# Flamingo block with a routed feed-forward: lower part of the second weights on VectorE, two full temporaries of hidden rows, bias added to the row ahead of the down projection

## What was changed

The subtraction that makes the lower part of W2 (`split2`) moves from GpSimd to VectorE. In an expert's steps 0 to 2 it stands behind the subtraction for W1; in step 3 it stands behind the second pair of hidden units. `hid` grows from two slots of 512 columns to two slots of 640, so that units of five blocks have two slots as the others have, and ScalarE's wait for such a unit goes one unit further back. In `result`, VectorE first adds the scaled bias to the row and then, when the down projection of the block is done, the scaled PSUM result; before, it added bias to the PSUM result in a temporary `yo`, and then the scaled temporary to the row. TensorE's wait before an expert's first down projection is on `y_ready` in place of `y_added`.

```diff
--- before.py
+++ after.py
@@ -272,9 +272,8 @@
         xr = [B(f"xr{i}", [P, NB, ROW]) for i in range(2)]
         hB = B("hB", [P, D])
         hBT = [[B(f"hBT{p}{i}", [P, DC, CAP], F32R) for i in "hl"] for p in range(2)]
-        hid = B("hid", [P, 2 * 512])
+        hid = B("hid", [P, 2 * CAP])
         hidT = [[B(f"hidT{p}{i}", [P, UNITS, CAP], F32R) for i in "hl"] for p in range(2)]
-        yo = B("yo", [P, D])
         b2b = B("b2b", [P, D])
         oacc = [acc[0][:, :], acc[1][:, :], sc[0][:, 0, :], sc[0][:, 1, :], tp[1][:, :]]
         up = sc[1]
@@ -359,7 +358,7 @@
         hid_hi = sem("hid_hi")
         hid_ready = sem("hid_ready")
         down_full = sem("down_full")
-        y_added = sem("y_added")
+        y_based = sem("y_based")
         y_ready = sem("y_ready")
         y_scattered = sem("y_scattered")
@@ -398,7 +397,7 @@
         def hid_of(j, k):
-            return hid[:, (j % 2) * 512:(j % 2) * 512 + k * P] if k < NB else hid[:, 0:CAP]
+            return hid[:, (j % 2) * CAP:(j % 2) * CAP + k * P]
         def for_each_size(eng, n, work):
@@ -652,14 +651,6 @@
-            def split2(i, hi):
-
-                pool.wait_ge(w2_hi, hi)
-                stand_alone(pool)
-                pool.tensor_tensor(W2[i][1][:, :, :], raw2[i][:, :, :], W2[i][0][:, :, :].bitcast(F32),
-                                   ALU.subtract).then_inc(w2_ready, 1)
-
-            split2(0, 1)
             pool.wait_ge(phase_b, 1)
             with pool.Fori(0, NE // 2) as it:
                 for odd in range(2):
@@ -667,15 +658,12 @@
                     n, first = blocks_of(pool, e), blocks_before(pool, e)
                     def scatter(b):
-                        pool.wait_ge(y_ready, first + (b + 1))
+                        pool.wait_ge(y_ready, beyond(first + (b + 1)))
                         stand_alone(pool)
                         pool.indirect_dma_start(
                             out_flat, bass.IndirectOffsetOnAxis(ap=xr[odd][:, b, C_TOK:C_TOK + 1].bitcast(I32), axis=0),
                             xr[odd][:, b, 0:D], None, bounds_check=TOK - 1, oob_is_err=False).then_inc(y_scattered, 16)
-                    for fq in range(FQ):
-                        unless_last(pool, it, odd == 1 and fq == FQ - 1,
-                                    lambda: split2((fq + 1) % 2, e * FQ + (fq + 2)))
                     for b in range(NB):
                         per_block(pool, n, b, scatter)
             pool.wait_ge(y_scattered, blocks_before(pool, 0, NE) * 16 + LAST_ROWS)
@@ -855,7 +843,7 @@
             def hidden(first_unit, j, k, col, alone):
                 u = first_unit + j
-                wait(act, hid_ready, u if alone or k == NB else u - 1)
+                wait(act, hid_ready, u if alone else u - 1)
                 for h in range(parts_of(k)):
                     dst = hid_of(j, k)
                     if k == NB:
@@ -925,7 +913,7 @@
         @block.vector
         def _(dve):
-            begin_at_one(dve, y_added)
+            begin_at_one(dve, y_ready)
             done = [0]
             def small(ins):
@@ -1239,8 +1227,16 @@
                 dve.tensor_tensor(hidT[par][1][:, j, 0:k * P], hid_of(j, k), hi.bitcast(F32),
                                   ALU.subtract).then_inc(hid_ready, 1)
+            def split2(i, hi):
+
+                dve.wait_ge(w2_hi, hi)
+                stand_alone(dve)
+                dve.tensor_tensor(W2[i][1][:, :, :], raw2[i][:, :, :], W2[i][0][:, :, :].bitcast(F32),
+                                  ALU.subtract).then_inc(w2_ready, 1)
+
             split1(0, 1)
             split1(1, 2)
+            split2(0, 1)
             dve.wait_ge(phase_b, 1)
             n0 = blocks_of(dve, 0)
             for j in range(NB):
@@ -1269,13 +1265,12 @@
                         def result(b):
+                            r, scale = xr[odd][:, b, 0:D], xr[odd][:, b, C_SCALE:C_SCALE + 1]
+                            dve.wait_ge(b2_loaded, e * 16 + 16)
+                            dve.scalar_tensor_tensor(r, b2b[:, :], scale, r, ALU.mult, ALU.add).then_inc(y_based, 1)
+                            dve.wait_ge(y_based, first + (b + 1))
                             dve.wait_ge(down_full, first + (b + 1))
-                            dve.wait_ge(b2_loaded, e * 16 + 16)
-                            wait(dve, y_ready, first + b)
-                            dve.tensor_tensor(yo[:, :], oacc[b], b2b[:, :], ALU.add).then_inc(y_added, 1)
-                            dve.wait_ge(y_added, beyond(first + (b + 1)))
-                            dve.scalar_tensor_tensor(xr[odd][:, b, 0:D], yo[:, :], xr[odd][:, b, C_SCALE:C_SCALE + 1],
-                                                     xr[odd][:, b, 0:D], ALU.mult, ALU.add).then_inc(y_ready, 1)
+                            dve.scalar_tensor_tensor(r, oacc[b], scale, r, ALU.mult, ALU.add).then_inc(y_ready, 1)
                         def if_block(j):
                             if j is not None:
@@ -1286,11 +1281,15 @@
                         units((0, 1))
                         if_block(at[0])
                         unless_last(dve, it, odd == 1 and fq >= 2, lambda: split1(fq % 2, nth + 3))
+                        if fq < FQ - 1:
+                            split2((fq + 1) % 2, nth + 2)
                         if_block(at[1])
                         if fq == FQ - 1:
                             for b in range(NB):
                                 per_block(dve, n, b, result)
                         units((2, 3))
+                        if fq == FQ - 1:
+                            unless_last(dve, it, odd == 1, lambda: split2((fq + 1) % 2, nth + 2))
                         if_block(at[2])
@@ -1593,7 +1592,7 @@
                         def down(b):
                             if fq == 0:
-                                pe.wait_ge(y_added, beyond(first))
+                                pe.wait_ge(y_ready, beyond(first))
                             for j in range(UNITS):
                                 last = three(oacc[b], hidT[fq % 2], W2[fq % 2],
                                              lambda z: z[:, j, b * P:(b + 1) * P], lambda z: z[:, j, :],
```

## The computation

```python
h   = layernorm(x)                                # x: 4096 tokens x 512
e   = argmax(softmax(h @ gate_w.T + gate_b))      # one of 8 experts
buf[e, pos] = h                                   # at most 640 rows for each expert
hdn  = relu(einsum("ecd,edf->ecf", buf, w1) + b1) # 512 -> 2048
eout = einsum("ecf,efd->ecd", hdn, w2) + b2       # 2048 -> 512
out  = x + tanh(g_ffn) * eout[e, pos] * top_prob  # scattered back to the tokens
```

## The kernel as it stood

| | before |
|---|---|
| time, median of 3 runs | 1270.52 us (1267.97 to 1270.58) |
| time of the profiled execution | 1270.41 us |
| its span | 1268.7 us |
| TensorE matmul (PE) | 1129.5 us, 89% |
| VectorE (DVE) | 660.7 us, 52% |
| ScalarE (ACT) | 519.4 us, 41% |
| GpSimd (POOL) | 475.4 us, 37% |

### Its profile

How to read it: one execution, slowest core, us unless ns; L and a number is a source line. 1 busy time by engine, 2 the same in 40 slices (tenths; PEclk the granted TensorE clock), 3 DMA queues, 4 the chain that set the end, 5 groups by cost and what they waited for, 6 DMA issues and landing times.

```text
span 1268.7 us, 21221 instructions
## 1 busy us (share of the span) xinstructions
PE 1129.5 (89%) x6864; PEld 1022.2 (81%) x6865; DVE 660.7 (52%) x1188; ACT 519.4 (41%) x795; POOL 475.4 (37%) x429
## 2 busy tenths in 40 slices
PE   6879999999999988469988799988899999987885
PEld 5679999999999987348877689877799889976774
DVE  5667777778777854323264513364423362253552
ACT  3455566655566642224235223325224323223331
POOL 2155666666666663401233211143211132131342
PEclk9989999999999997669999889999899999998898
DMA  9901212211122211052435242164231242224330
GB/s 320 379 7 51 84 74 83 94 68 67 63 83 73 73 41 40 33 193 68 135 102 195 102 152 68 69 211 151 84 121 69 68 156 84 98 92 160 137 123 16
DMA packets 66652, 136.03 MB, mean 107 GB/s; under 512 B 4165, under 2 KB 4433, under 8 KB 66445
## 3 DMA queue, kind: packets, MB, share of 16 engines
q1 hardware_dynamic: 60677, 120.03, 27.4%
q0 software_dynamic: 4720, 12.83, 2.7%
q10 hardware_dynamic: 1048, 0.45, 0.1%
HBM read 101.51 MB, written 34.49 MB: 107 GB/s over the span
## 4 chain that ended last, share of the span: by engine, by line
PE 81%; issue 7%; DVE 5%; ACT 3%; DMA 2%; POOL 2%; SPq 0%; DVEq 0%; ACTq 0%; POOLq 0%
PE sc L1362 12%; PE sc L1364 12%; PE sc L1363 12%; PE acc L1362 11%; PE acc L1363 11%; PE acc L1364 11%; PE tp L1384 3%; PE sc L1404 1%; DMA raw_w<-in_L_xattn_out_w_dram 1%; PE tp L1419 1%; PE tp L1545 1%; PE tp L1453 1%; ACT ctxTh L777 1%; PE tp L1364 1%; PE tp L1363 1%
## 5 line engine op out<-in xcount | busy, mean ns | idle before, releaser
L866 ACT ACTIVATE hid<-sc,b1T 128x320 f32<-128x320 f32 (+2 forms) x176 | 91.9, 523 | 402.6 <-PE sc L1364 345.7
L659 POOL TENSOR_TENSOR W20l<-raw_w,W20h 128x2048 fp32r<-128x2048 f32 x16 | 76.8, 4800 | 258.7 <-ACT W20h L838 258.7
L659 POOL TENSOR_TENSOR W21l<-raw_w,W21h 128x2048 fp32r<-128x2048 f32 x16 | 76.7, 4791 | 249.5 <-ACT W21h L838 249.5
L1237 DVE CAST hidT1h<-hid 128x256 fp32r<-128x256 f32 (+2 forms) x64 | 32.5, 508 | 207.5 <-ACT hid L866 204.8
L583 POOL TENSOR_TENSOR s<-s,mx 128x1232 f32<-128x1232 f32 x32 | 72.3, 2263 | 41.2 <-DVE mx L1058 41.0
L1362 PE MATMUL sc<-hBT0l,W11h 128*128 128x320 f32 (+2 forms) x192 | 65.7, 342 | 22.2 <-issue 22.2
L1237 DVE CAST hidT0h<-hid 128x256 fp32r<-128x256 f32 (+2 forms) x64 | 27.6, 432 | 109.3 <-ACT hid L866 107.1
L592 POOL TENSOR_TENSOR s<-s,rden 128x1232 f32<-128x1232 f32 x32 | 72.1, 2253 | 28.6 <-DVE rden L1107 28.6
L1362 PE MATMUL acc<-xnTl,WqTh 128*128 128x256 f32 x256 | 74.8, 292 | 3.3 <-DVE xnTl L1115 3.3
L1362 PE MATMUL sc<-hBT0l,W10h 128*128 128x320 f32 (+2 forms) x192 | 65.2, 339 | 12.4 <-issue 10.9
L1364 PE MATMUL acc<-xnTh,WqTh 128*128 128x256 f32 x256 | 72.3, 283 | 0.0
(11 more groups left out here) (242 smaller groups left out, 3732.2 us busy)
## 6 DMA issues: line engine op xcount, KB each, us to landing
raw_w<-in_L_ffn_w_dram SPq DMA_DIRECT2D x64, 1024.0 KB, 5.1
dispatched_rows<-row SPq DMA_DIRECT2D x1, 10320.0 KB, 41.2
xr<-dispatched_rows SPq DMA_DIRECT2D x7, 1290.0 KB, 8.2
x_in<-in_x_dram SPq DMA_DIRECT2D x16, 512.0 KB, 4.7
row<-in_x_dram SPq DMA_DIRECT2D x16, 512.0 KB, 3.6
out_dram<-row SPq DMA_DIRECT2D x16, 512.0 KB, 2.8
raw_w<-in_L_xattn_Wkv_w_dram SPq DMA_DIRECT2D x2, 1024.0 KB, 13.3
b2b<-in_L_ffn_b_dram SPq DMA_DIRECT2D x8, 256.0 KB, 4.0
```

What stands on the lines that cost most here:

```text
L659: pool.tensor_tensor(W2[i][1][:, :, :], raw2[i][:, :, :], W2[i][0][:, :, :].bitcast(F32), ALU.subtract).then_inc(w2_ready, 1)
L866: act.activation(dst, up_out(j, k, h), ACT.Relu, bias=b1T[:, bass.ds(col + j, 1)]).then_inc(hid_made, 2 // parts_of(k))
L1237: dve.tensor_copy(hi, hid_of(j, k)).then_inc(hid_hi, 1)
```

## On the chip

Run time went up by 0.98%.

| | before | after |
|---|---|---|
| time, median | 1266.71 us (16 runs) | 1278.46 us (16 runs) |
| ratio, 95% interval | | 1.0098 (1.0076 to 1.0119) |
| span of the profiled execution | 1268.7 us | 1269.8 us |
| first expert matmul to the last one, in the trace | 702.7 us | 708.4 us |
| last matmul to the end | 10.5 us | 9.5 us |

The kernel became slower by 1%. The two profiled executions lie only 1.1 us apart. The trace of after had an attention stage 3.5 us shorter (its first expert matmul is at 551.9 us, before at 555.4), which is taken for chance: in the eight kernels traced for this document that matmul lies anywhere from 550.4 to 558.0 us. The traced execution of after took 1271.53 us, 7 us less than its kernel's median, and that of before 1270.41 us, 4 us more than its own. So the traces are compared over the expert stage, and the size of the effect is taken from the timed runs.

The account below looks back on a forecast made before the run. TensorE was taken to set the end from 575 us on. Savings of 4 us (lower hidden parts), 3 us (hidden rows), 2 us (its own sequencer) and 0.7 us (the end) made about 10 us, so 1261 us, between 1252 and 1268.

Parts of the forecast that it names:

- the 39.3 us of issue: TensorE's waits on its own sequencer in the expert stage, mostly where experts change; 2 us of them were to go.
- the 2 us: Part of TensorE's 39.3 us on its own sequencer, where a held result sat ahead of a hidden unit; counted as gain.
- what the move does on VectorE: Expert stage: some 30 subtractions of 2.3 us add about 70 us to VectorE; holds by GpSimd's 4.8 us subtraction go.
- the waits for data: TensorE's waits in the expert stage: 3 of 9.6 us for ScalarE's hidden rows, 4 of 4.3 us for lower parts go.
- The 0.7 us forecast for the end: At the very end, one instruction follows the last matmul instead of two, 0.7 us less.
- the other side: In two-block experts the 2.3 us subtraction delays hidden units about half a microsecond in some 16 steps: 1274 us; slower 0.07.

## Review

### Why the prediction was wrong

The forecast was 10 us less than the 1270.52 us that three runs had given, so 1261 us. Over 16 runs each, the kernel before took 1266.71 us and the changed one 1278.46, 12 us more (ratio 1.0098, 1.0076 to 1.0119).

**The main cause.** The change asks for the rows of the next expert earlier, just as TensorE jumps to the next turn of the expert loop and waits for code, and both use the same DMA engines. With the subtraction off GpSimd nothing holds VectorE's `result`, the scatters leave 5.5 us earlier, and behind them the rows (1290 KB) are asked for 7 us earlier (722.93 us against 729.99 us; against TensorE's stop at the turn 5.3 us earlier). With the DMA engines busy the jump cost 8.64 us instead of 5.29, and 8.55 instead of 5.92 at the other turn of this kind. In the eight kernels traced, these two turns took 5.3 to 6.3 us where the DMA engines moved 8 to 91 GB/s in them, and 8.4 to 9.2 us where they moved 182 to 265. From before to after the three turns of the loop grew by 6.3 us in all, and without them the expert stage was no longer than before (684.0 against 684.5 us). That is about half of the 12 us; the rest is seen in no trace. With one such transfer added to the kernel before, a copy that nothing reads, these two turns took 8.41 us each and the kernel 1280.21 us, 1.0122 of before (1.0097 to 1.0146): adding the cause alone makes a loss.

The raw W2 loads move too: VectorE ends its subtraction 2.2 us behind the one for W1, where GpSimd ended some 4.5 us behind it. With the rows and the W2 loads both held until the first hidden unit of the next step was out, and the changed kernel otherwise as it was, it took 1264.19 us, 0.9988 of before (0.9970 to 1.0007). So the loss goes with when these loads leave; VectorE's longer work shows no cost in the traces, in which the stage without the turns is as long as before. How much of the loss belongs to which load is not shown (see what stays open).

That TensorE waits for code at the turn is a reading. In the gap of before, the hidden rows that it needs were there 2.19 us into 5.29, and it waited on for nothing that the profile shows, while packets of the instruction queues came in. In the longer gap of after the first of these packets came later, 4.5 us into it against 1.4. The Trainium skill, page Runtime: NRT & Kernel Launch, section Instruction fetch mechanics, says that a branch out of the window of code at hand forces a DMA fetch of the target before the engine goes on. The trace agrees: the instruction queues carry packets in the gaps, which last 5.29 us with little other traffic. That data on its way makes it longer, to 8.64 us, the runs show and that section doesn't say.

**The step that failed: the 39.3 us of issue.** They were read as TensorE's own time, mostly where experts change, of which 2 us would go with the held result. They hang on what else the DMA engines carry at that moment: the largest group went to 49.4 us. And the 2 us were not there to be had: with the result no longer held and the rows kept out of the gap, the two turns took 5.40 and 5.64 us, against 5.29 and 5.92 before. The prediction saw that results come earlier, and didn't ask what they set free.

**Right: what the move does on VectorE.** It was said that GpSimd's subtraction also held VectorE up, and that 2.3 us of VectorE's own would cost less than these holds. The scalar_tensor_tensor went from 1.70 us on the mean to 0.75, and the longest from 4.4 us to the same 0.75. The Trainium skill, page SBUF — State Buffer, section SBUF: two separate sides, says that VectorE and GpSimd share a pair of ports as an exclusive lock for the whole instruction, also where a VectorE instruction has two inputs in SBUF and GpSimd's reads from it. The trace agrees: with GpSimd's subtraction running from 717.40 to 722.21 us, the addition with an input in PSUM took 0.68 us, and the scalar_tensor_tensor behind it, with both tensors in SBUF, 4.38.

**Right in size, but no gain: the waits for data.** Forecast were 7 us less of waits for hidden rows and their lower parts. They did shrink, from 14.4 us in all (9.6, 4.3 and 0.5) to 7.1 (6.2 and 0.9). But TensorE's gaps in the experts did not: from 59.8 us in all to 67.1 after. With the rows and W2 loads held they were 58.8 us, only 1 us less, as the waits called issue were 49.5 us there against 45.3 before. Why these took the place isn't shown for each; at the one turn followed here, the wait for data lay under the wait for code. With the two full temporaries and the bias ahead alone, and the subtraction left on GpSimd, the kernel took 0.9992 of before (0.9963 to 1.0020). The 0.7 us forecast for the end came: from the last matmul on it took 9.5 us in place of 10.5.

**Wrong: the other side.** The named way to a slower kernel was VectorE's longer work delaying the hidden units. The waits for VectorE and ScalarE shrank, and the loss went away with VectorE's work unchanged, by holding loads alone. That this way's 1274 us lies near the measured time is luck.

**Why 12 us, when the two traces differ by 5.7 us in the expert stage.** This isn't shown. Both traced executions have a mean granted clock of 0.942. The timed runs of after have a lower one than those of before, 0.940 against 0.947, and within a kernel the runs with a lower clock are the longer ones: 5 and 8 us for each 0.01 in two sets of runs of before, 9 us in those of after. By these slopes the 0.007 goes with 4 to 6 us. That doesn't say which comes first: the granted clock falls inside the gap (0.50 from 731.0 to 732.2 us, ahead of TensorE's return at 732.35), so longer gaps by themselves lower the mean. Behind the gap TensorE ran at the lower of the two clocks (0.50 granted, 1.2 against 2.4 GHz; a matmul of 320 columns took 0.47 us in place of 0.31) in both kernels, for some 5.2 us before and 5.4 after. No timed run but the traced one has a trace.

**What stays open.** How the loss divides between the rows at the turn and the W2 loads inside an expert. With the rows alone held the kernel took 1274.14 us, 1.0095 of before (1.0059 to 1.0132), though the turns were back at 5.40 and 5.64 us in the trace; but the traced execution took 1267.42 us and the other four 1271.55 to 1276.47, so what those lost isn't seen. With the W2 loads alone held, more weakly, it took 1.0059 (1.0037 to 1.0081). And holding the W2 loads may bring a gain of its own that has nothing to do with the loss: outside the three turns the traced expert stage was 676.9 and 678.2 us in the two kernels that hold them, and 684.5 in the kernel before, which doesn't. The same holds in the kernel before would tell, and were not run.

### To carry to other kernels

When a faster engine passes a semaphore on earlier, follow it to the DMA queue: what load does it release, and what runs on the DMA engines at that time. In a kernel with branches and loops, as in this one, a wait called issue behind a jump need not be a fixed cost (5.29 us became 8.64 here), and a large load is better asked for when TensorE is past the jump than right at it. And a wait for data that lies under another wait is no gain to be had.

### What the runs showed of the hardware

The jump of TensorE at the loop's turn to an expert of five blocks cost 5.3 to 6.3 us in the four kernels whose DMA engines moved 8 to 91 GB/s in the gap, and 8.4 to 9.2 us in the four where they moved 182 to 265 GB/s. The matmuls behind such a gap ran at the lower granted clock at first (0.50), 0.47 us in place of 0.31 for 320 columns, behind the short gap as behind the long one.
